# Moving the small products of a causal attention stage to other beats, and the order of VectorE's work within a beat

### What does this kernel compute?

```python
xn = (x - mu) / jnp.sqrt(var + 1e-06) * ln_g + ln_b
qkv = xn @ w_qkv.T + b_qkv                      # 16 heads of 16 features
scores = jnp.einsum('bhqd,bhkd->bhqk', q, k) * scale
scores = jnp.where(causal[None, None], scores, -jnp.inf)
probs = jax.nn.softmax(scores / TEMP, axis=-1)  # TEMP = 0.1
gate = jnp.clip(jax.nn.sigmoid(xn @ w_ent.T + b_ent), 0.1, 2.0)[:, None, None, :, 0]
out = jnp.einsum('bhqk,bhkd->bhqd', probs * gate, v)
attn = (out.reshape(b, s, h) @ w_out.T + b_out) * 0.1
...
x = _layernorm(x + attn, axis=-1)
x = _layernorm(x + _L0_ffn_ref(x, ...), axis=-1)
```

### What does the change do?

The tables of slots are new. The products `at` and `pj` change their units' beats: two of the four `at` move into step `(b, 1)` of their own sequence, and `pj` of step `(b, 0)` to its last third, with its stores and loads behind it. The chain of maxima does its five instructions in three beats. Within a beat, VectorE's work on small products (`ot`, `v`, `pj`) now stands ahead of the beat's row maximum; before, it stood behind. In the fill, the load of `x[1]` and the first half of the stacks go to the end of their step.

```diff
-        SHIFT = 32
-        M1_SLOT = 37
-        XT_SLOT = (9, 12, 15, 18)
-        PJ_SLOT = {0: (23, 28, 33, 39), 1: (9, 15, 20, 26)}
-        AT_SLOT = (48, 51, 55, 58)
-        Y_SLOT = (66, 71, 76, 81)
-        V_SLOT = (40, 44, 49, 55, 65, 71, 76, 81)
-        GATE_SLOT, VX0_SLOT, VX1_SLOT = 58, 66, 10
-        OT_SLOT = {0: {45: 3, 61: 0, 89: 1, 92: 2}, 1: {32: 3, 58: 0, 61: 1, 84: 2}}
-        M0_SLOT = {0: 87, 1: 87}
-        M0_CHAIN, M1_CHAIN = BEATS // 2 + 1 + SHIFT, SHIFT
-        PARTS_OUT = {0: (35, 45), 1: (22, 33)}
+        SHIFT = 28
+        M1_SLOT = 33
+        XT_SLOT = (6, 15, 19, 23)
+        PJ_SLOT = {0: (65, 70, 79, 87), 1: (6, 15, 20, 25)}
+        AT_SLOT = {0: {2: 2, 27: 3}, 1: {2: 0, 88: 1}}
+        Y_SLOT = (37, 46, 51, 56)
+        V_SLOT = (29, 37, 41, 46, 55, 64, 69, 78)
+        GATE_SLOT, VX0_SLOT, VX1_SLOT = 49, 53, 10
+        OT_SLOT = {0: {10: 3, 42: 0, 61: 1, 75: 2}, 1: {11: 3, 51: 0, 60: 1, 74: 2}}
+        M0_SLOT = {0: 83, 1: 83}
+        M0_CHAIN, M1_CHAIN = BEATS // 2 + 1 + SHIFT, SHIFT + 1
+        CHAIN = {0: (0,), 1: (1, 2), 2: (3, 4)}
+        PARTS_OUT = {0: (78, 95), 1: (23, 36)}
...
-                if hg == 0 and (mid or 0 <= b + 2 < B):
+                if hg == 0 and (mid or 0 <= b < B - 2):
...
-                    if f["proj"] and n == BEATS // 2:
+                    if f["proj"] and hg == 1 and n == BEATS // 2:
                         stacks(0)
...
                 if f["proj"]:
-                    if not mid and (b, hg) == (-1, 0):
-                        need(sp, stk[0][0], 192)
+                    if hg == 0:
+                        stacks(0)
                     stacks(1)
+                if (b, hg) == (-1, 0):
+                    sp.wait_ge(stk[0][0], 192)
+                    need(sp, xn_ready, NT)
+                    sp.dma_start(xin[:], x[1].rearrange("(t p) n -> p t n", p=P)).then_inc(x_in, 16)
...
@@ def step of VectorE, for n in range(BEATS): the row maximum and the chain
-                    if f["ahead" if n >= SHIFT else "main"]:
-                        us, ns = score_at(u, n)
...
                     if n - 1 in OT_SLOT[hg] and f["tail" if OT_SLOT[hg][n - 1] == 3 else "main"]:
                         chunk_sums(OT_SLOT[hg][n - 1])
                     if n - 2 in OT_SLOT[hg] and f["tail" if OT_SLOT[hg][n - 2] == 3 else "main"]:
                         chunk_out(OT_SLOT[hg][n - 2])
-                    if f["main"] and 0 <= n - M1_CHAIN <= 4:
-                        maxima(u, 1, n - M1_CHAIN)
...
+                    if f["proj"] and n - 2 in PJ_SLOT[hg]:
...
+                    if f["ahead" if n >= SHIFT else "main"]:
+                        us, ns = score_at(u, n)
...
+                    if f["main"] and n - M1_CHAIN in CHAIN:
+                        for stage in CHAIN[n - M1_CHAIN]:
+                            maxima(u, 1, stage)
+                    if f["ahead"] and n - M0_CHAIN in CHAIN:
+                        for stage in CHAIN[n - M0_CHAIN]:
+                            maxima(u + 1, 0, stage)
...
@@ the transposes at, TensorE
-                        elif k == 0:
-                            need(pe, o_out, 4 * u)
+                        else:
+                            need(pe, o_out, 4 * (2 * b if hg else 2 * b - 1) + 3 + half)
```

More of the change, by code:

```diff
@@ L242, in evac_of @@
             if kind == "at":
-                return at_out, 4 * (b - 1) + k + 1
+                return at_out, at_no(b, hg, k)
             if kind == "v":
@@ L256, in evac_of, with at_no @@
             return y_sum, 4 * (b - 1) + k + 1
+        def at_no(b, hg, k):
+            return 4 * (b if hg else b - 1) + k + 1
         def chunk_no(u, k):
@@ L269, in tasks @@
             if f["epi"]:
-                out.update({s: ("at", k) for k, s in enumerate(AT_SLOT)})
                 out.update({s: ("y", k) for k, s in enumerate(Y_SLOT)})
+            if f["main"] if hg else f["epi"]:
+                out.update({s: ("at", k) for s, k in AT_SLOT[hg].items()})
             if f["vals"]:
@@ L440, in step @@
                 for n in range(BEATS):
-                    if not mid and (b, hg, n) == (-1, 0, 46):
+                    if not mid and (b, hg, n) == (-1, 0, 94):
                         need(pool, pj_lo, 4)
@@ L546, in step @@
                                        ACT.Copy).then_inc(pj_mid, 1)
-                    if f["epi"] and n - 1 in AT_SLOT:
-                        k = AT_SLOT.index(n - 1)
+                    if (f["main"] if hg else f["epi"]) and n - 1 in AT_SLOT[hg]:
+                        k = AT_SLOT[hg][n - 1]
                         kt, half = divmod(k, 2)
-                        need(act, at_ps, 4 * (b - 1) + k + 1)
+                        need(act, at_ps, at_no(b, hg, k))
                         act.activation(AOT[:, kt, 512 * half:512 * half + 512], bank_of("at", b, hg, k), ACT.Copy).then_inc(at_out, 1)
@@ L667, in step @@
                         chunk_out(OT_SLOT[hg][n - 2])
-                    if f["main"] and 0 <= n - M1_CHAIN <= 4:
-                        maxima(u, 1, n - M1_CHAIN)
                     if f["main"] and n == M1_SLOT + 1:
                         maxima_out(u, 1)
-                    if f["ahead"] and 0 <= n - M0_CHAIN <= 4:
-                        maxima(u + 1, 0, n - M0_CHAIN)
                     if f["ahead"] and n == M0_SLOT[hg] + 1:
                         maxima_out(u + 1, 0)
[L676 to L686, removed]
                     if f["vals"] and n - 2 in V_SLOT:
@@ L703, in step @@
                             v.tensor_tensor(vst[:, 2 * t:2 * t + 2, :], vs, bv[:, 1:2, :].to_broadcast([P, 2, P]), ALU.add)                             .then_inc(v_sum, 1)
+                    if f["proj"] and n - 2 in PJ_SLOT[hg]:
+                        k = PJ_SLOT[hg].index(n - 2)
+                        half, isk = divmod(k, 2)
+                        e = 4 * (u + 2) + k
+                        src = (kp if isk else qp)[:, 0, 512 * half:512 * half + 512]
+                        need(v, pj_hi, e + 1)
+                        need(v, pj_lo, e - 1)
+                        need(v, pj_mid, e - 1)
+                        v.scalar_tensor_tensor(out=rest[:, k % 2, :], in0=bank_of("pj", b, hg, k), scalar=bqk[:, 2 * isk + hg:2 * isk + hg + 1],
+                                               in1=src, op0=ALU.add, op1=ALU.subtract).then_inc(pj_rest, 1)
@@ new lines, in step @@
+                    if f["ahead" if n >= SHIFT else "main"]:
+                        us, ns = score_at(u, n)
+                        i, idx = divmod(ns, NCH)
+                        j, c, a, w = S_ITEMS[idx]
+                        need(v, sc, BEATS * us + ns + 1)
+                        if a + w == P * (j + 1):
+                            v.tensor_tensor_reduce(out=psS[:, ns % 3, 0:w], in0=psS[:, ns % 3, 0:w], in1=mask_qk[:, 512 - w:512], scale=1.0,
+                                                   scalar=-3e38, op0=ALU.add, op1=ALU.max, accum_out=m2[:, i, j, c:c + 1]).then_inc(mx, 1)
+                        else:
+                            v.tensor_reduce(m2[:, i, j, c:c + 1], psS[:, ns % 3, 0:w], AX.X, ALU.max).then_inc(mx, 1)
@@ new lines, in step @@
+                    if f["main"] and n - M1_CHAIN in CHAIN:
[4 more added lines that the diff above has]
+                            maxima(u + 1, 0, stage)
+                    if f["norm"] and 0 <= n - STAT_SLOT < NT:
+                        moments(b + 2, n - STAT_SLOT)
+                    if f["norm"] and 0 <= n - STAT_SLOT - NT < 4:
+                        means(b + 2, (2 * (n - STAT_SLOT - NT), 2 * (n - STAT_SLOT - NT) + 1))
@@ L704, in step @@
+                    if f["norm"] and 0 <= n - NORM_SLOT < NT:
+                        normalized(b, b + 2, n - NORM_SLOT)
+                    if not mid and (b, hg, n) == (-1, 1, 0):
+                        need(v, w_in, 16 * WEIGHTS)
+                        v.tensor_scalar(bg[:], bg[:], -1.0, None, ALU.mult).then_inc(bias_ok, 1)
+                        v.tensor_scalar(bo[:], bo[:], 0.1, None, ALU.mult).then_inc(bo_ok, 1)
                     if f["vals"] and 0 <= n - GATE_SLOT < 3:
@@ L715, in step @@
                             v.tensor_scalar(gate[:, 3, :], gate[:, 2, :], 0.1, 2.0, ALU.max, ALU.min).then_inc(v_gate, 1)
[L716 to L726, removed]
                     for stage in (13, 5, 3, 2, 7, 9):
```

### What does the profiler show before the change?

The page is one execution under the profiler, slowest core; times in us unless marked ns, Lnnn a source line. Parts: engine busy times, 40 slices in busy tenths (PEclk is TensorE's granted clock), DMA queues, the critical chain, the costliest instruction groups (busy, mean ns, idle before and its releaser), DMA issues. The chain is left out here.

```text
span 2571.5 us, 42696 instructions
## 1 busy us (share of the span) xinstructions
PE 2328.3 (91%) x14763; PEld 1285.7 (50%) x14763; DVE 1836.2 (71%) x5284; ACT 1464.4 (57%) x3272; POOL 639.5 (25%) x559
## 2 busy tenths in 40 slices
PE   5899999999999999999895999999999987999994
PEld 2345444444444444445442566666666654555552
DVE  4878777887878878877763567676667863477676
ACT  2365666666666666666573466666664223565552
POOL 4101212211212112131022122221212135345613
PEclk8899999999999999999997999999999998999997
DMA  7543444425344353434213000000000003333324
GB/s 131 104 76 56 99 78 79 80 52 108 76 76 83 61 109 68 67 74 70 44 35 107 25 17 9 17 9 17 9 17 9 1 11 101 91 84 89 92 55 90
DMA packets 138565, 159.17 MB, mean 62 GB/s; under 512 B 23218, under 2 KB 108637, under 8 KB 138256
## 3 DMA queue, kind: packets, MB, share of 16 engines
q1 hardware_dynamic: 128560, 140.09, 27.2%
q0 software_dynamic: 9216, 14.78, 3.0%
q10 hardware_dynamic: 576, 1.57, 0.2%
HBM read 105.18 MB, written 61.74 MB: 65 GB/s over the span
## 5 line engine op out<-in xcount | busy, mean ns | idle before, releaser
L569 ACT ACTIVATE pf<-psT 128x512 f32<-128x512 f32 (+3 forms) x1536 | 672.4, 497 | 390.2 <-PE psT L891 297.2
L660 DVE CUSTOM_DVE_ANT_0 psS<-psS,mask_qk 128x128 f32<-128x128 f32 (+3 forms) x1024 | 495.4, 500 | 208.6 <-PE psS L879 205.7
L879 PE MATMUL psS<-ks,qs 96*128 96x512 bf16 (+3 forms) x1536 | 504.5, 332 | 33.8 <-DVE m L660 15.6
L888 PE MATMUL psT<-qs,ks 99*128 99x512 bf16 (+3 forms) x1536 | 491.8, 328 | 9.6 <-ACT pf L569 8.1
L663 DVE TENSOR_REDUCE m<-psS 128x1 f32<-128x512 f32 x512 | 350.3, 684 | 48.2 <-PE psS L879 45.5
L860 PE MATMUL psO<-pf,vx 128*32 128x512 f32 (+3 forms) x3072 | 292.9, 499 | 0.0
L879 PEld LDWEIGHTS psS<-ks,qs 96*128 96x128 bf16 x1536 | 150.1, 98 | 266.1 <-issue 93.9
L1428 POOL TENSOR_TENSOR l_pn<-l_pr,l_rs 128x1024 f32<-128x1024 f32 x64 | 121.3, 1896 | 549.3 <-DVE l_rs L1657 549.2
L891 PE MATMUL psT<-mask_kq,ident_b 128*128 128x128 bf16 x1024 | 223.6, 220 | 0.0
L888 PEld LDWEIGHTS psT<-qs,ks 99*128 99x128 bf16 x1536 | 150.7, 98 | 115.6 <-ACT pf L569 68.6
L1395 POOL DMA_INDIRECT chosen_scratch<-h_xb,rowT x128 | 128.5, 1004 | 120.2 <-DVE h_xb L1833 74.6
(11 more groups left out here) (281 smaller groups left out, 4080.6 us busy)
## 6 DMA issues: line engine op xcount, KB each, us to landing
qs<-part_scratch SPq DMA_DIRECT2D x192, 128.0 KB, 6.2
ks<-part_scratch SPq DMA_DIRECT2D x192, 128.0 KB, 6.7
part_scratch<-qp SPq DMA_DIRECT2D x32, 384.0 KB, 2.6
part_scratch<-kp SPq DMA_DIRECT2D x32, 384.0 KB, 3.4
xin<-in_L_attn_x_dram SPq DMA_DIRECT2D x8, 1024.0 KB, 12.5
xres<-in_L_attn_x_dram SPq DMA_DIRECT2D x8, 1024.0 KB, 15.3
x_scratch<-xn SPq DMA_DIRECT2D x32, 256.0 KB, 2.1
l_xu<-x_scratch SPq DMA_DIRECT2D x16, 512.0 KB, 3.9
```

The lines of the kernel that those rows point to most:

```text
L569: act.activation(pf[:, m % RING, h, 0:w], psT[:, n % 3, 0:w], ACT.Exp, scale=SCALE).then_inc(ex, 1)
L660: v.tensor_tensor_reduce(out=psS[:, ns % 3, 0:w], in0=psS[:, ns % 3, 0:w], in1=mask_qk[:, 512 - w:512], scale=1.0, scalar=-3e38, op0=ALU.a ...
L879: pe.matmul(psS[:, ns % 3, 0:w], qs[g1][0:QK_ROWS, i, P * j:P * j + P], ks[g1][0:QK_ROWS, i, a:a + w], start=True, stop=True).then_inc(sc, 1)
L888: last = pe.matmul(psT[:, n % 3, 0:w], ks[hg][:, i, P * j:P * j + P], qs[hg][:, i, a:a + w], start=True, stop=not diag)
```

### How fast was the old version?

| what | value |
| --- | --- |
| median of 3 runs | 2582.24 us (2580.3 to 2582.35) |
| the profiled execution | 2573.22 us, its span 2571.5 us |
| mean granted TensorE clock, share of full speed | 0.974 |
| TensorE matmuls busy | 2328.3 us (91% of the span) |
| VectorE busy | 1836.2 us (71%) |
| ScalarE busy | 1464.4 us (57%) |
| GpSimd busy | 639.5 us (25%) |

### Did it help?

Run time went up by 2.1%.

The changed kernel took 2633.36 us (median of 4 runs, 2631.78 to 2640.66) beside 2581.69 us for the kernel before: ratio 1.0206, 95% interval 1.0187 to 1.0226, so about 52 us slower. From the first key-row product of one step `(b, 0)` to that of the next, the mean of five pairs of units in the traces is 173.7 us where it was 164.6 us. The loss is therefore in the steady causal stage, some 9 us in each pair.

The account below looks back on a forecast made before the run. The prediction took TensorE to bound the causal stage: 2582 us, less 49 us of bank and chain waits, plus 5 us for maxima behind emptyings, about 2538 us, range 2510 to 2577; faster 0.82.

Parts of the forecast that it names:

- TensorE bounds the stage: Causal stage, about the first 1,380 us: TensorE's matmuls busy 150 to 151 us of each 164 us stretch.
- 13 to 14 us of idle time: TensorE's idle remainder in each steady stretch of two units, taken as what can be had, seven times over.
- the waits for the shared bank (46.7 us): TensorE's waits on the small product's bank over the causal stage; with the chain's 73 us, two thirds expected to go.
- The distances: Beats between tasks on the small product's bank: now mostly 4 to 10 instead of 3 to 5.
- The step that failed most: Row-maximum chain: 26.3 us of waits counted in the 73 us, since it ends two and four beats before its transpose.
- the two thirds that the prediction had counted on: Share of the 73 us of bank and chain waits expected to go: 49 us.
- The rival named: Output products start at beat 37, not 66; residual landing after beat 39 stalls VectorE, near 2600 us; slower 0.09.
- the rival's price of 9 us a pair of units: VectorE standing for a late residual, maxima queued behind: 9 us a stretch would use up the gain.
- The charge for the new order within a beat, 5 us: VectorE's maximum stands behind an emptying that waits for ScalarE's copy; three score banks cover most, 5 us charged.
- one gain: New beats, shorter chain and earlier bank emptying together remove two thirds of 73 us of TensorE waits, 49 us.
- ScalarE's exponentials: TensorE's waits for them in the causal stage, listed at 8.1 us, with no change to them in the sum.

### Why was the prediction wrong?

The main cause is a collision that the new beats made long. The chain of row maxima was moved three beats earlier and so runs beside GpSimd's 4.5 us addition of the bias to the residual, which blocks VectorE's small copies until it ends: 2.7 to 4.1 us in seven steps, 24.1 us in all, where in the kernel before the copies that met it, mostly its end, took 8.0 us in all. In six of the steps TensorE then stands and, for some 3 to 7 us behind that, has a granted clock of one half. With only that addition held until the chain was through, the changed kernel took 2593.0 us, a ratio of 1.0058 where it had been 1.0206, so the collision costs 38 of the 52 us. Put alone into the kernel before, it made that one slower by 34 us (ratio 1.0132).

Point by point:

- That TensorE bounds the stage held. That its 13 to 14 us of idle time in each pair of units can be had did not: it grew to 17.9 us of 172, and with the addition held and the old order within a beat it was still 10.9 us of 163.6, while about as many matmuls count as busy for 152.7 us in place of 150.2 to 150.9 us.
- That the waits for the shared bank (46.7 us) would mostly go held, and by more than forecast: 9.6 us are left in the changed kernel. The distances were misread on the way: within a unit the tasks stand 4 to 6 beats apart in the new tables, not mostly 4 to 10, and 2 to 6 in the old; 10 and 11 occur only from one unit to the next.
- The step that failed most: the row-maximum chain, with its 26.3 us of waits, was counted among what goes, because it ends two to four beats ahead of its transpose. The distance was counted in beats, as if each instruction of the chain took what it took in the kernel before, and it was not asked what GpSimd runs in those beats. In two beats there is no room for an instruction that is blocked for 4 us; the wait stayed at 26.9 us. With the addition held it fell to 5.6 us, more than the two thirds that the prediction had counted on.
- The rival named was close and still another: it had the residual's load come too late for the output product. The load took as long as before (14.9 us against 15.3 us), the addition behind it began as early in its step (in one steady step 22.1 us after the first key-row product, 21.9 us before), and no row shows VectorE waiting for the sum. It was the addition itself, on time, that blocked the chain beside it. That the rival's price of 9 us a pair of units is also the measured loss of a pair is chance.
- The charge for the new order within a beat, 5 us, was mis-sized: TensorE's wait for maxima went from 28.1 to 73.0 us, and the order cost 25 us on the new beats (ratio 1.0058 with it, 0.9962 with the old order, both with the addition held). On these beats three score banks did not cover a VectorE that stands 128.9 us for ScalarE in place of some 33 us. With only the emptyings of the values and of the query-key projection put back behind the maximum, and the addition held, the ratio was 0.9970: those two cost 23 of the 25 us.
- The beats and the new order were taken together as one gain, without asking what each brings. They take the same waits: on the old beats the new order lowered the bank's waits to 16.8 us and paid for it in maxima (ratio 0.9994, no difference); on the new beats, with the old order, those waits were at 18.9 us already, and the order had little left to earn and its price still to pay.
- ScalarE's exponentials were taken as fixed at 8.1 us. The new beats raised their wait to 27.6 us, and to 35.4 us under the old order. With the addition held and the old order, the new beats came out 10 us under the kernel before (ratio 0.9962), where the prediction had 49 us for them and the order together. Which of the moved tasks delays ScalarE was not tried.

The loss of some 52 us is made of 38 us for the collision and 25 us for the order, less 10 us for the new beats with the addition held. These are differences along one row of runs, so they add up by construction; that collision and order are separate causes is shown by the other way round, where the collision cost 40 us under the old order.

### What carries over to other kernels?

Before an instruction chain is moved to other beats, look at what every other engine runs in them, not only at the distance to its reader: here a chain of 0.2 us instructions met a 4.5 us addition on GpSimd. Put an emptying ahead of the instruction that frees the bottleneck's banks only if it waits for nobody else; one that waits for a third engine can hand that engine's lateness on: it cost some 23 us on the new beats, though nothing on the old ones, where VectorE stood 90.5 us for the projection's copies. And two measures aimed at the same wait are not added.

### What was unexpected of the hardware?

VectorE's copy from 32-bit to 16-bit of 32 columns, 0.18 us where nothing on GpSimd meets it, lasted until the end of GpSimd's addition, 3.76 us in one step and up to 4.09 us, and the profile counts that as busy time: VectorE's 1837.2 us of busy time after, beside 1836.2 us before, show nothing of it; the longest duration in the tile's list does (4090 ns beside a median of 177). The maximum with its operand in PSUM, beside the same addition, took its usual 0.70 us.

A stand of TensorE of about 4 us was followed by 6.2 us at a granted clock of 0.50, its level of 1.2 GHz, in which the score product of 512 columns took 0.63 us and not 0.38 us. So such a stand costs more than its length: the collision's 5.4 us a step stand beside a mean blocked time of 3.4 us (24.1 us in seven steps). Holding the addition also took away 37.6 us at half clock (44.4 to 6.8 us). By the score product's two durations that is worth 37.6 x (1 - 0.38 / 0.63) = 15 us, an estimate; it would cover the 14 us between the 24.1 us and the 38 us, but no run separates the two.
